# Decoder layers on one core: a new place for VectorE's mask scans, weight loads in parts, and a cosine from the squared sine of half the angle

## The diff under test

Five things are done together. The mask scans go to slots listed in `SCANS` (19 of 32 before slot 32, 8 from slot 43 on), where they stood on each even slot, and the load of the next tile follows them there. Inside a slot, DVE does copies out of PSUM first, then `split_self`, then the scan, and then the longer jobs. The 14 constant loads become three sets, and PE, ACT and DVE each wait for the set that they need; the order of the loads changes, and the rearranging of `w_q2`, `w_k2` on POOL and the lambda terms move behind the first batch's amplitudes. The cosine is now 1 - 2 sin²(half the angle): ACT takes the sine of half the angle directly from tanh, and DVE squares it and applies the -2 and +1. The first-half k projections go from slots 34 and 37 to 41 and 42.

```diff
-K2_EARLY, Q2_EARLY, V2_EARLY = {34: 0, 37: 1}, {45: 0, 51: 1}, 38
+K2_EARLY, Q2_EARLY, V2_EARLY = {41: 0, 42: 1}, {45: 0, 51: 1}, 38
+SCANS = (0, 2, 4, 5, 7, 8, 10, 12, 13, 16, 17, 19, 21, 23, 25, 26, 28, 29, 31, 33, 35, 36, 38, 39, 43, 45, 48, 52, 54, 57, 60, 62)
...
# SP
+            load(head_scale[:], t["log_scale"].partition_broadcast(P), amp_in)
+            load(w_amp[:, :, 0:D], chunks("WqaT"), amp_in)
             load_xT(Batch(0))
+            load(w_amp[:, :, D:], chunks("WkaT"), amp_in)
+            load(w_phi[:, :, 0:D], chunks("WqpT"), phi_in)
...
-                    if n % 2 == 0:
-                        m = n // 2 + 2
+                    if n in SCANS:
+                        m = SCANS.index(n) + 2
...
# ACT
-            act.wait_ge(const_in, 16 * N_CONST)
+            table("exp_ln")
+            act.wait_ge(amp_in, 16 * N_AMP)
...
                 for i, h in enumerate(halves):
-                    wait(act, b, "abs_t", i)
-                    nc.scalar.activation(sn[:, h, :], sn[:, h, :], ACT.Sin, scale=-float(np.pi), bias=float(np.pi / 2)
-                                         ).then_inc(sem["cos"], 1)
+                    wait(act, b, "sin", i)
+                    nc.scalar.activation(sn[:, h, :], sn[:, h, :], ACT.Sin, scale=PI_IN / 2).then_inc(sem["half_sin"], 1)
...
# DVE
-            def phase_magnitudes(b):
+            def cosines(b):
                 for i, h in enumerate((slice(0, 2), slice(2, TB))):
-                    wait(dve, b, "sin", i)
-                    v.scalar_tensor_tensor(sn[:, h, :], sn[:, h, :], -1.0, sn[:, h, :], ALU.mult, ALU.max
-                                           ).then_inc(sem["abs_t"], 1)
+                    wait(dve, b, "half_sin", i)
+                    v.tensor_tensor(sn[:, h, :], sn[:, h, :], sn[:, h, :], ALU.mult).then_inc(sem["half_sq"], 1)
+                    wait(dve, b, "half_sq", i)
+                    v.tensor_scalar(sn[:, h, :], sn[:, h, :], -2.0, 1.0, ALU.mult, ALU.add).then_inc(sem["cos"], 1)
...
# DVE, a slot of the turn: the scan leaves the place ahead of the copies out of PSUM
-                    if X is not None and n % 2 == 0:
-                        scan_mask(X, n // 2)
                     if A is not None and n in T1_LATE:
                         stack_self(A, 1, T1_LATE[n])
...
                     if P_ is not None and n in V1:
                         self_attention_values(P_, V1.index(n))
+                    if A is not None and n in SPLIT1_LATE:
+                        split_self(A, 1, SPLIT1_LATE[n])
+                    if P_ is not None and n in SPLIT1_EARLY:
+                        split_self(P_, 0, SPLIT1_EARLY[n])
+                    if X is not None and n in SCANS:
+                        scan_mask(X, SCANS.index(n))
+                    if T is not None and n == LAST_BACK:
+                        cross_reciprocals(T)
...
# PE
-            pe.wait_ge(const_in, 16 * N_CONST)
+            pe.wait_ge(amp_in, 16 * N_AMP)
             pe.wait_ge(pool_const, POOL_CONST)
-            pe.wait_ge(dve_const, DVE_CONST)
+            pe.wait_ge(dve_const, DVE_FIRST)
```

More of the change, by code:

```diff
@@ L67 @@
 SPLIT1_EARLY, T1_EARLY = each(47, 3), each(49, 3)
+SCANS = (0, 2, 4, 5, 7, 8, 10, 12, 13, 16, 17, 19, 21, 23, 25, 26, 28, 29, 31, 33, 35, 36, 38, 39, 43, 45, 48, 52, 54, 57, 60, 62)
+assert len(SCANS) == 2 * H
 LAST_BACK, MEAN_AT, RMS_AT, ATT2_AT, WO2_AT = 3, 7, 8, 10, (12, 13)
@@ L149 @@
     abs_x=TB, exp_x=TB, ln_x=TB, relu=TB, softplus=TB, v1_sb=2, sq1=TB, ss1=TB, rs_ln=1, rs=1, rs_scaled=1, amp_n=TB,
-    phi_sb=TB, tanh=2, sin=2, abs_t=2, cos=2, w_cos=TB, w_sin=TB, hi1=4 * TB, lo1=4 * TB, dup1=6 * TB,
+    phi_sb=TB, tanh=2, sin=2, half_sin=2, half_sq=2, cos=2, w_cos=TB, w_sin=TB, hi1=4 * TB, lo1=4 * TB, dup1=6 * TB,
     q1_stacked=2 * TB, k1_stacked=2 * TB, den1=QUADS1, rden1=QUADS1, att1=QUADS1,
@@ L282, in build @@
         w_in, w_ready = ctx.enter_context(nc.semaphore("w_in")), ctx.enter_context(nc.semaphore("w_ready"))
-        const_in, const_ok = (ctx.enter_context(nc.semaphore(n)) for n in ("const_in", "const_ok"))
+        amp_in, phi_in, late_in = (ctx.enter_context(nc.semaphore(n)) for n in ("amp_in", "phi_in", "late_in"))
         passed = ctx.enter_context(nc.semaphore("passed"))
@@ L430, in build @@
         block = ctx.enter_context(nc.Block())
-        N_CONST, POOL_CONST, DVE_CONST = 14, 7, 12
+        N_AMP, N_PHI, N_LATE = 3, 3, 8
+        POOL_CONST, DVE_FIRST, DVE_LAMBDA, DVE_LAST = 7, 6, 9, 11
         @block.sync
@@ L438, in chunks, with load @@
                 return t[name].rearrange("(c p) n -> p c n", p=P)
[L440 to L458, removed]
+            def load(dst, src, landed):
+                sp_.dma_start(dst, src).then_inc(landed, 16)
             def load_xT(b):
@@ L507, in stack2 @@
                                       scratch[r, part].rearrange("(h d) s -> d h s", h=HALF)).then_inc(st_in[r], 16)
+            load(head_scale[:], t["log_scale"].partition_broadcast(P), amp_in)
+            load(w_amp[:, :, 0:D], chunks("WqaT"), amp_in)
             load_xT(Batch(0))
+            load(w_amp[:, :, D:], chunks("WkaT"), amp_in)
+            load(w_phi[:, :, 0:D], chunks("WqpT"), phi_in)
+            load(w_phi[:, :, D:], chunks("WkpT"), phi_in)
+            load(w_v1[:], chunks("WvT"), phi_in)
+            load(lam_in[:], t["lam4"].partition_broadcast(P), late_in)
+            load(w_o1[:], chunks("WoT"), late_in)
+            for i, name in enumerate(("xW_q", "xW_k")):
+                sp_.dma_start(w_new[i], chunks(name)).then_inc(w_in, 16)
+            load(w_v2[:], chunks("xW_v"), late_in)
+            load(w_o2[:], chunks("xW_o"), late_in)
+            load(w_ffn[:], chunks("w_block"), late_in)
+            load(w_route[:], t["w_router"].partition_broadcast(P), late_in)
+            load(rms_col[:], t["rms_tiled"], late_in)
+            load(half_mask[:], t["half_rows"], late_in)
             for turn in MAIN:
@@ L568, in _, with order_weights @@
             pool.wait_ge(pool_const, POOL_CONST)
[L570 to L577, removed]
+            def order_weights():
+                pool.wait_ge(w_in, 2 * 16)
+                for i, w in enumerate((w_q2, w_k2)):
+                    for c in range(DC):
+                        for half in range(2):
+                            cols = slice(half * D, (half + 1) * D)
+                            nc.gpsimd.tensor_copy(w[:, c, cols].rearrange("p (j h d) -> p j h d", j=2, h=HALF),
+                                                  w_new[i][:, c, cols].rearrange("p (h j d) -> p j h d", j=2, h=HALF)
+                                                  ).then_inc(w_ready, 1)
             def square_amplitudes(b, a):
@@ L664, in body @@
                             rotate(P_, a)
+                        if P_.n == 0:
+                            order_weights()
             def again(b):
@@ L703, in table, with lambda_exps @@
                     act_func_set_id=TABLES[functions]))
-            act.wait_ge(const_in, 16 * N_CONST)
+            table("exp_ln")
+            act.wait_ge(amp_in, 16 * N_AMP)
+            nc.scalar.activation(head_scale[:], head_scale[:], ACT.Exp).then_inc(act_const, 1)
             act.wait_ge(pool_const, POOL_CONST)
[L707 to L710, removed]
+            def lambda_exps():
+                act.wait_ge(dve_const, DVE_LAMBDA)
+                nc.scalar.activation(lam_sum[:], lam_sum[:], ACT.Exp).then_inc(act_const, 1)
             def rsqrt(b, out, in_, scale, eps, ready, ln_event, event):
@@ L835, in body @@
                         phases(P_)
+                        if P_.n == 0:
+                            lambda_exps()
             def again(b):
@@ L858, in _ @@
             v = nc.vector
[L859 to L866, removed]
             v.memset(bad[:], 0.0).then_inc(dve_const, 1)
@@ L873, in _, with lambda_sums, lambda_weights @@
                 v.memset(bank_o[:, :], 0.0).then_inc(dve_const, 1)
-            dve.wait_ge(act_const, 2)
+            dve.wait_ge(act_const, 1)
             v.tensor_scalar(head_scale[:], head_scale[:], DH ** -0.5, None, ALU.mult).then_inc(dve_const, 1)
[L876 to L879, removed]
             dve.wait_ge(pool_const, POOL_CONST)
+            dve.wait_ge(dve_const, DVE_FIRST + 1)
+            def lambda_sums():
+                dve.wait_ge(late_in, 16 * N_LATE)
+                v.tensor_tensor(lam_prod[:], lam_in[:, 0:4:2, :], lam_in[:, 1:4:2, :], ALU.mult).then_inc(dve_const, 1)
+                dve.wait_ge(dve_const, DVE_LAMBDA - 1)
+                v.tensor_reduce(lam_sum[:], lam_prod[:].rearrange("p a (h d) -> p a h d", d=DH), AX.X, ALU.add
+                                ).then_inc(dve_const, 1)
+            def lambda_weights():
+                v.tensor_scalar(w_o2[:], w_o2[:], rms_col[:], 1.0 - LAMBDA_INIT, ALU.mult, ALU.mult
+                                ).then_inc(dve_const, 1)
+                dve.wait_ge(act_const, 2)
```

(29 more changed lines are left out.)

## What the kernel has to compute

```python
# x (8, 512, 256), ctx (8, 512, 256), mask (8, 16, 512, 512) all zeros, 16 heads of 16
q_amp, k_amp = heads(softplus(x @ Wqa.T)), heads(softplus(x @ Wka.T))
q_phi, k_phi = heads(pi * tanh(x @ Wqp.T)), heads(pi * tanh(x @ Wkp.T))
q_amp, k_amp = q_amp / sqrt(mean(q_amp**2) + eps), k_amp / sqrt(mean(k_amp**2) + eps)
scores = (q_amp*cos(q_phi)) @ (k_amp*cos(k_phi)).T + (q_amp*sin(q_phi)) @ (k_amp*sin(k_phi)).T
x = layernorm(x + merge(softmax(causal(scores * scale)) @ v) @ Wo.T)      # self-attention
s1, s2 = q1 @ k1.T * SCALE + mask, q2 @ k2.T * SCALE + mask               # q from x, k and v from ctx
out = (softmax(s1) - lam * softmax(s2)) @ v                               # lam from four small vectors
x = layernorm(x + merge(rms(out) * (1 - 0.8)) @ W_o)                      # cross-attention
x = layernorm(x + where(in_top_384(x @ w_router), gelu(x @ w_block), x))  # routed block
```

## Where the time went without the edit

| | before |
|---|---|
| time, median of 3 runs (lowest to highest) | 1538.34 us (1528.35 to 1545.24) |
| the profiled execution's own time / its span | 1542.9 us / 1541.3 us |
| mean granted TensorE clock | 0.914 |
| busy PE / DVE / ACT / POOL, us | 1210.4 / 881.2 / 902.3 / 446.3 |
| chain that ended last, shares by engine | PE 50%, DMA 15%, DVE 15%, ACT 10%, issue 7%, POOL 3% |
| `mask_t` loads: count, KB each, median us from issue to landing | 256, 512.0, 4.9 |

### Profiler output for the unedited kernel

How to read it: one execution, slowest core, us unless ns; L and a number is a source line. 1 busy time by engine, 2 the same in 40 slices (tenths; PEclk the granted TensorE clock), 3 DMA queues, 4 the chain that set the end, 5 groups by cost and what they waited for, 6 DMA issues and landing times.

```text
span 1541.3 us, 21378 instructions
## 1 busy us (share of the span) xinstructions
PE 1210.4 (79%) x7586; PEld 505.4 (33%) x7586; DVE 881.2 (57%) x2330; ACT 902.3 (59%) x1011; POOL 446.3 (29%) x531
## 2 busy tenths in 40 slices
PE   5486789788987888778896888779897788868652
PEld 2233233324342343324332243324333243313122
DVE  2546455566565656557566665556565666455444
ACT  2553566675656756576656756666556757454730
POOL 3535113312252223503243222602243122101203
PEclk9688799999998999899998999989998999988976
DMA  3103465564756554574746645674646547777620
GB/s 119 42 1 69 121 157 150 131 181 112 163 130 170 146 127 113 137 205 103 171 110 156 169 107 145 136 182 126 148 120 130 171 104 188 176 194 159 201 87 16
DMA packets 104686, 206.86 MB, mean 134 GB/s; under 512 B 10368, under 2 KB 66048, under 8 KB 104576
## 3 DMA queue, kind: packets, MB, share of 16 engines
q1 hardware_dynamic: 103424, 201.24, 52.6%
q0 software_dynamic: 1152, 4.19, 0.9%
HBM read 184.43 MB, written 20.97 MB: 133 GB/s over the span
## 4 chain that ended last, share of the span: by engine, by line
PE 50%; DMA 15%; DVE 15%; ACT 10%; issue 7%; POOL 3%; SPq 1%; ACTq 0%; DVEq 0%; POOLq 0%
PE psM L1420 14%; DMA mask_t<-mask_dram 12%; PE psO L1568 10%; PE psM L1485 7%; PE psM L1431 6%; PE psS L1551 5%; PE psO L1533 4%; PE psS L1518 4%; ACT ex L733 3%; ACT ex L725 3%; DMA scratch<-stag 2%; DVE mask_t L888 2%; ACT L701 2%; DVE st L895 1%; DVE stag L1004 1%
## 5 line engine op out<-in xcount | busy, mean ns | idle before, releaser
L733 ACT ACTIVATE ex<-psS 128x1024 f32<-128x1024 f32 x512 | 507.4, 1024 | 332.3 <-PE psS L1551 331.2
L1568 PE MATMUL psO<-ex,vals 128*17 128x512 f32 x2048 | 292.8, 646 | 20.7 <-DVE oT L1016 16.5
L610 POOL TENSOR_SCALAR_AFFINE_SELECT ex<-ex 128x256 f32<-128x256 f32 (+1 forms) x224 | 108.7, 500 | 592.1 <-ACT ex L725 591.6
L888 DVE SCALAR_TENSOR_TENSOR mask_t<-mask_t 128x512 f32<-128x512 f32 x256 | 185.4, 726 | 161.0 <-DMA mask_t<-mask_dram 160.7
L1551 PE MATMUL psS<-q_st,k_st 64*128 64x512 f16 x1024 | 200.4, 405 | 65.3 <-ACT ex L733 62.2
L725 ACT ACTIVATE ex<-psS 128x1024 f32<-128x1024 f32 x160 | 162.8, 1022 | 6.8 <-PE psS L1518 6.6
L1551 PEld LDWEIGHTS psS<-q_st,k_st 64*128 64x128 f16 x1024 | 46.1, 94 | 333.7 <-ACT ex L733 169.3
L1431 PE MATMUL psM<-ident,stag 128*128 128x128 f16 x1024 | 82.9, 236 | 88.7 <-DVE stag L989 45.7
L1004 DVE CAST stag<-psM 128x512 f16<-128x512 f32 x64 | 44.2, 690 | 136.4 <-PE psM L1485 136.3
L804 ACT ACTIVATE k_st<-psM 128x1024 f16<-128x1024 f16 x64 | 65.7, 1026 | 94.8 <-PE psM L1431 94.1
L1518 PE MATMUL psS<-q_st,k_st 128*128 128x384 f16 (+3 forms) x512 | 100.8, 312 | 24.3 <-ACT ex L725 16.1
(11 more groups left out here) (135 smaller groups left out, 1753.6 us busy)
## 6 DMA issues: line engine op xcount, KB each, us to landing
mask_t<-mask_dram SPq DMA_DIRECT2D x256, 512.0 KB, 4.9
scratch<-stag SPq DMA_DIRECT2D x64, 256.0 KB, 2.2
k_st<-scratch SPq DMA_DIRECT2D x128, 128.0 KB, 6.0
q_st<-scratch SPq DMA_DIRECT2D x128, 128.0 KB, 4.3
xT<-xT_dram SPq DMA_DIRECT2D x8, 512.0 KB, 7.6
x_tok<-x_dram SPq DMA_DIRECT2D x8, 512.0 KB, 8.8
ctxT<-ctxT_dram SPq DMA_DIRECT2D x8, 512.0 KB, 5.7
out_dram<-y POOLq DMA_DIRECT2D x8, 512.0 KB, 7.5
```

Source lines behind the costliest of these rows:

```text
L610: nc.gpsimd.affine_select(out=view, in_=view, compare_op=ALU.is_ge, fill=0.0, base=0, pattern=[[0, view.shape[1]], [1, P]], channel_multip ...
L733: nc.scalar.activation(ex2(g), pair(b, 2, g)[:, :], ACT.Exp, scale=DH ** -0.5).then_inc(sem["exps2"], 1)
L888: v.scalar_tensor_tensor(low, low, 0.0, high, ALU.not_equal, ALU.logical_or, accum_out=mask_bad[:, n:n + 1]).then_inc(sem["mask_seen"], 1)
L1568: ins = mm(psO[0][32 * stream:32 * stream + VW, :], vals2[:, kb, 2 * q + hh, :], ex2(2 * i + hh)[:, j * BANK:(j + 1) * BANK], start=(kb == ...
```

## On the chip

New time over old: 0.9497, so faster.

The changed kernel takes 1456.63 us (median of 4 runs, 1452.76 to 1462.27) where the kernel before, with a fourth run added, takes 1533.34 us: 0.9497 of it, 95% interval 0.942 to 0.9575, so about 77 us less.

What follows compares the result with a forecast made beforehand. No engine was taken as full; lists kept in order on engines that wait for each other bound the kernel. Savings of 8 + 18 + 32 less 2 gave 56 us, so 1482 us, range 1440 to 1522.

Steps and rivals of the forecast that it cites:

- The scans: Late in the turn, fewer scans and copies ahead of them: a fifth of DVE's tile waits, 32 us saved, 2 us charged.
- The cosine: ACT at slot 40 no longer waits for DVE's magnitudes: 18 us saved; DVE pays at most 2.4 us more a batch.
- The start: PE's first matmul begins near 9 us instead of 17.93, with three loads and x ahead: 8 us saved.
- The k projections: Moved to slots 41 and 42, they fill some of the same gap on PE at ACT's sines; no size given.
- The rival: Slots 41 and 42: `psM` claims and DVE's half-sine waits hold PE 9 us a turn, some 1555 us; slower by over 1% 0.08.

## Looking back

### Why the prediction was right in direction, and short by a term

The main cause of the measured outcome is where the mask scans stand. With the scans alone put back on the even slots, the changed kernel takes 1488.4 in place of 1456.6 us: 31.8 us, the largest of five parts. The others, each taken back alone: the old cosine 17.2 us (1473.9), the k projections in slots 34 and 37 15.4 us (1472.0), the old start 12.2 us (1468.8), VectorE's old order inside a slot 7.1 us (1463.7, with a spread that overlaps). These sizes are good to some us only: the kernel before took 1533.3 us beside the changed kernel, but 1535.6 to 1538.8 beside these runs, and counted against it the five are 29.5, 14.9, 13.1, 6.8 and 4.8 us. Their sum is 83.7 us the one way and 69.1 the other; the whole change measured 77. The parts also lean on each other, as told below, so no sum of them is exact.

- **The scans, forecast as 32 us less and 2 more.** The size came out, but partly by luck: the 32 was a fifth of VectorE's 160.7 us of idle time for mask tiles, and no trace gave the fifth. The forecast was that scans late in the turn wait for their tiles, and that copies out of PSUM stand behind them. That the load is what costs is shown: on even slots, with a quarter of each load and the same scans, the kernel took 1447.8 us where whole loads took 1488.4. With the scans alone put back on even slots, what stood behind a late tile was the split of the next batch's self-attention operands: in one turn the scan of slot 52 waited 3.28 us, and TensorE waited 2.74 us for the split behind it. In the kernel before it was also the copies, in the middle of the turn: a scan in slot 42 waited 2.52 us, and TensorE 3.07 us for the copy of self-attention values behind it. These waits of TensorE come to 20.0 us before and 1.5 in the changed kernel, and they stay at 1.5 with the scans alone back on even slots and with the old order alone: either part removes them, so taking back one part prices them at nothing. What the new slots cost early in the turn was charged at 2 us; slots 12 to 15 take 13.4 us with them and 12.3 with even slots, in five turns alone some 5 us, and why was not taken apart. That is already inside the 31.8.
- **The cosine, forecast as 18 us.** The size is right, 14.9 to 17.2 us, with 29.6 us of ScalarE's idle time back when VectorE's magnitudes are. But in the kernel before the magnitudes were late behind the same scan of slot 42, and with the old cosine put back they were late behind copies of the moved k projections. How much of the 18 us the new slots of the scans would have given without the half sine was not run. VectorE's extra time stayed under the forecast of at most 2.4 us a batch: two squares and two scalings take 4.8 us where the two magnitudes took 2.7 on average.
- **The start, forecast as 8 us.** Right: the first matmul begins at 7.2 us, where 9 was estimated, and with the old start put back alone the first scan comes 8.9 us later and the time rises by 6.8 to 12.2 us.
- **The k projections, forecast as filling "some of the same gap", with nothing in the sum.** This is the step that failed. Taken back, they are 13.1 to 15.4 us (single runs lie 8 to 18 above the changed kernel's median), most of what lies between the 56 us forecast and the 77 measured. In slots 32 to 39 they cost 2.9 us a turn, and at slots 41 and 42, beside ScalarE's table load, tanh and sines, 1.3 us. TensorE's waits for the cross-attention's exponentials show the gap that they fill: 62.2 us in the kernel before, 35.2 in the changed one, 55.4 with the k projections back and 62.5 with the old cosine back. It takes both parts to close it.
- **The rival: six claims of the two `psM` banks in slots 41 and 42 and VectorE waiting there for the half sines, and 1555 us.** It did not come. TensorE's waits for the copies of the self-attention values fell from 20.0 to 1.5 us, VectorE waited for a half sine once, 3.4 us, and slots 40 to 43 went from 18.8 to 16.6 us.

VectorE's idle time before scans fell by 73 us, from 160.7 to 87.8, and the chain of waits had 12% of the span, 185 us, on mask loads; the new slots of the scans gave 32 us of time. Neither number is what a wait is worth: with quarter loads on even slots 110 us of such idle time went (140.2 to 30.3), and 41 us of time with it. Where the loads themselves set the pace, new slots do not help: the last cross-attention turn, with no batch in the first two stages, took 114.4 us before and 113.5 after, and 97.5 with quarter loads.

### What to carry to other kernels

On an engine that goes through its work in order, look at what stands behind a wait, and not only at the wait: side work with a late input belongs in slots that are long enough for its load, and behind what other engines need. Where one engine must be busy with something else for some microseconds (here ScalarE with its sines), other engines' jobs of the same stretch can be moved in, and that deserves a term of its own in the sum: the same two projections cost 2.9 us a turn in one place and 1.3 in another. And a part that is taken back alone shows only what no other part also removes: TensorE's 20.0 us of waits for value copies came back with neither the old slots nor the old order.

### What the runs showed of the hardware

TensorE's stalls cost more than their own length. Its 7586 matmuls were busy for 1210.4 us before and 1186.8 after, with a mean granted clock of 0.914 and 0.944. Windows of the kernel before, around ScalarE's sines in one turn (the stretch, its length, then the busy time of PE, PEld, DVE, ACT and POOL, the granted clock, the DMA share and GB/s):

```profile
816.00:820.00 4.00, 1.06 (x4) 0.66 (x4) 3.49 (x5) 0.68 (x2) 1.21 (x1) 0.82 1.05 216
820.00:824.00 4.00, 0.00 (x0) 0.00 (x0) 1.83 (x3) 3.89 (x5) 3.34 (x3) 0.50 0.18 69
824.00:828.00 4.00, 3.89 (x18) 1.11 (x18) 0.36 (x1) 1.89 (x3) 4.00 (x4) 0.50 0.00 0
```

and of the kernel with scans on even slots, around the 2.74 us wait:

```profile
812.00:815.00 3.00, 0.32 (x2) 0.02 (x2) 1.98 (x8) 1.71 (x2) 0.00 (x0) 0.79 0.37 125
815.00:818.00 3.00, 2.94 (x24) 1.78 (x24) 2.75 (x11) 1.01 (x1) 0.00 (x0) 0.50 0.92 231
818.00:820.50 2.50, 2.50 (x12) 0.29 (x12) 0.99 (x5) 1.14 (x3) 0.00 (x0) 0.50 1.13 189
```

After TensorE has stood still for most of a stretch, the granted clock is 0.50, the lower of its two levels (1.2 of 2.4 GHz), and stays there for some microseconds of full work. In the changed kernel it is 1.00 from 759 to 776 us, beside the sines, and falls to 0.57 at 776 to 780 us, behind 4 us in which TensorE was busy for 1.37. The Trainium skill's page "TensorE: Matmul & The Clock Gate", in its section on HAM oscillation, describes a loop whose waits for transfers put the clock back each time, so that the work behind each wait runs at half rate. These windows agree, though here the waits are for other engines: at 0.50 sixteen transposes took 1.89 us, where the changed kernel at 1.00 took 1.07.

VectorE's scaling of a 128x1024 tile in SBUF took 0.69 us for the first half of a batch and up to 1.64 for the second, beside 1.21 to 1.22 us for the square. The Trainium skill's page "VectorE: DVE Perf Modes" says, in the section on mode 2×_2P, that a tensor_scalar between SBUF tiles can run at twice the rate of a tensor_tensor in fp32; the 0.69 us beside 1.21 agree. The 1.64 us fall where GpSimd is at its rotations, in all eight batches. In one turn of the changed kernel the slow scaling began at 774.22 us and ended at 775.86, 0.55 us behind the end of a GpSimd operation that ran from 773.13 to 775.31; GpSimd's next one, begun at 775.27, took 1.72 us where it takes 1.28 with VectorE at other work. It looks as if the two took turns, but no run keeps them apart.
